# A depthwise 3x3 convolution with power-of-two weights: quantising the weights of channels 48 to 383 on GpSimd

## The chip, the cores and the metric

The kernel runs on one core of a Trainium2 chip. A core has TensorE (matrix products; PE in the profile, PEld for its weight loads), VectorE (DVE), ScalarE (ACT), GpSimd (POOL) and SyncE (SP), each with an instruction queue of its own, and DMA engines that move data between HBM and SBUF. The engines run independently and wait for each other by semaphores. The metric is the device time of one execution in microseconds, lower is better; the kernel before takes 777.81 us, the median of three runs (777.61 to 778.19).

## The reference

The input x is fp32 of 32 images, 384 channels, 56 x 56 pixels; the weight is 384 x 1 x 3 x 3. x is rounded down to a grid of 2^-16 and clipped, every weight becomes a signed power of two, and a depthwise convolution (each channel with its own 3x3 kernel) follows.

```
xq    = clip(floor(x / 2**-16) * 2**-16, -2**15, 2**15 - 1)
shift = clip(round(log2(abs(w) + 1e-45)), -14, 0)
wq    = sign(w) * 2**shift              # then w + (wq - w)
out   = conv(xq, wq, padding 1, one group per channel)
```

## The kernel before

Work goes by tiles of three channels: 128 tiles, each with all 32 images of its channels laid out as a line of pixels that is cut into blocks of 128 along the partitions. The nine taps of a channel then become a band: two 128x128 matrices of weights, with which TensorE multiplies the blocks. An output tile is 128 x 2442 floats, an input tile 128 x 2444.

Per tile: SyncE loads x into one of eight buffers `xb` (L99; it waits for `lo_made`, that is for ScalarE's `low_part` of eight tiles before). The scaling (`shift`) is split, VectorE has 1984 columns (L215), ScalarE 460 (L118). VectorE makes the upper part `hi` in fp16 (L224) and the rest (L231), ScalarE the lower part `lo` in fp16 (L126), VectorE clips it (L238). TensorE convolves `hi` and `lo` with the bands, in two halves (L283). ScalarE moves each half from PSUM to `ob` (L134) and issues the store (L141); there are five `ob` buffers.

The bands of eight tiles (a group) are made while the group before is convolved, an eighth of them in each tile: TensorE spreads the quantised weights `wd` by products with a matrix of ones (L267), ScalarE moves the result into `bands` (L146). The first group is made at the start, in eight rounds that alternate between TensorE and ScalarE, ahead of tile 0's `low_part` in ScalarE's order.

The weights are quantised by VectorE in `quantise_weights` (L187 to L209) on 72 partitions: two bit operations find the magnitude `wa` and its power of two `wp`, eight more instructions round it, clip it, give it its sign, and eight write `wd`. After each of the first ten VectorE waits for it. The function is called twice: at the start for the first 48 channels (`EARLY`, two groups), ahead of everything else on VectorE, and for channels 48 to 383 at the end of VectorE's turn of tile 7. VectorE's order in a turn t is `shift(t+1)`, `rest(t)`, `high_part(t+1)`, `clip_low(t-1)`. TensorE waits for the second `wd_ready` at tile 8, where the bands of the third group begin (L299). GpSimd has no work of the program's.

Of the kernel before, what the change touches and what calls it, by code (L numbers as in the profile page):

```python
# [5 lines left out]
B, C, H, W = 32, 384, 56, 56  # L6
# [12 lines left out]
TILES = C // CH  # L19
TOUT = CH * OUT_BLOCKS  # L20
TIN = TOUT + 2
STEP = 8
GROUPS = TILES // STEP
GROUP = STEP * CH
EARLY = 2 * GROUP
BAND = 2 * P
BATCH = BAND // STEP
JOIN = 8
# [10 lines left out]
UNIT = 2.0 ** -24 / GRID  # L39
# [5 lines left out]
SHIFT_MIN = -14  # L45
SQRT2_UP = 1.41421366


def conv_kernel(nc, x_dram, w_dram, ones_dram, spread_dram, out_dram):
    fp32, fp16, i32 = mybir.dt.float32, mybir.dt.float16, mybir.dt.int32  # L50
    ALU, ACT = mybir.AluOpType, mybir.ActivationFunctionType

    ctx = ExitStack()
    with ctx:
        def sb(name, shape, dt):
            return ctx.enter_context(nc.sbuf_tensor(name, shape, dt))

        def sem(name):
            return ctx.enter_context(nc.semaphore(name))
# [7 lines left out]
        spread = sb("spread", [BUILD_K, JOIN], fp32)  # L67
        wd = sb("wd", [BUILD_K, JOIN, C], fp16)
        w0 = sb("w0", [BUILD_K, C], fp32)
        wa = sb("wa", [BUILD_K, C], fp32)  # L70
        wp = sb("wp", [BUILD_K, C], fp32)
        wg = sb("wg", [BUILD_K, C], fp32)
# [6 lines left out]
        spread_in = sem("spread_in")  # L79
        stored = [sem(f"stored{i}") for i in range(OB)]  # L80
        w_step = sem("w_step")
        wd_ready = sem("wd_ready")
        x_shifted = sem("x_shifted")
        act_shifted = sem("act_shifted")
        hi_ready = sem("hi_ready")
# [8 lines left out]
        block = ctx.enter_context(nc.Block())  # L94

        @block.sync
        def _(sp):
            def load(t):
                sp.dma_start(xb[:, t % XB, :], x_dram[t * P:(t + 1) * P, :]).then_inc(x_in[t % XB], 16)  # L99

            sp.dma_start(w0[:, :], w_dram).then_inc(w_in, 16)
            for t in range(XB):
                load(t)
            for t in range(XB, TILES):

                sp.wait_ge(lo_made, t - XB + 1)
                load(t)

            for s in range(OB):
                sp.wait_ge(stored[s], 16 * len(range(s, TILES, OB)))  # L110
# [65 lines left out]

        @block.vector
        def _(dve):
            steps = [0]

            def step(ins):

                steps[0] += 1
                ins.then_inc(w_step, 1)
                dve.wait_ge(w_step, steps[0])

            def quantise_weights(some):  # L187

                w, a, p, g = w0[:, some], wa[:, some], wp[:, some], wg[:, some]
                step(nc.vector.tensor_scalar(a.bitcast(i32), w.bitcast(i32), 0x7FFFFFFF, None, ALU.bitwise_and))  # L190
                step(nc.vector.tensor_scalar(p.bitcast(i32), a.bitcast(i32), 0x7F800000, None, ALU.bitwise_and))

                step(nc.vector.scalar_tensor_tensor(g, p, SQRT2_UP, a, ALU.mult, ALU.is_le))  # L193
                step(nc.vector.scalar_tensor_tensor(g, g, 1.0, p, ALU.add, ALU.mult))  # L194

                step(nc.vector.tensor_scalar(p, g, 2.0 ** SHIFT_MIN, 1.0, ALU.max, ALU.min))

                step(nc.vector.tensor_scalar(g, w, 0.0, None, ALU.is_lt))
                step(nc.vector.scalar_tensor_tensor(a, w, 0.0, g, ALU.is_gt, ALU.subtract))  # L199
                step(nc.vector.tensor_tensor(g, a, p, ALU.mult))  # L200

                step(nc.vector.tensor_tensor(a, g, w, ALU.subtract))  # L202
                step(nc.vector.tensor_tensor(p, w, a, ALU.add))

                dve.wait_ge(spread_in, 16)
                for j in range(JOIN):
                    last = nc.vector.tensor_scalar(wd[:, j, some], p, spread[:, j:j + 1], 1 / UNIT, ALU.mult,  # L207
                                                   ALU.mult)
                last.then_inc(wd_ready, 1)  # L209

            def shift(t):

                x = xb[:, t % XB, 0:ON_DVE]
                dve.wait_ge(x_in[t % XB], (t // XB + 1) * 16)
                nc.vector.tensor_scalar(x, x, UNIT, QUARTER, ALU.mult, ALU.subtract).then_inc(x_shifted, 1)  # L215

            def high_part(t):

                dve.wait_ge(x_shifted, t + 1)
                dve.wait_ge(act_shifted, t + 1)  # L220
                if t >= HB:

                    dve.wait_ge(sums_ready, (t + 1 - HB) * 2)  # L223
                nc.vector.tensor_scalar(hi[:, t % HB, :], xb[:, t % XB, :], -HI_LIMIT, HI_LIMIT, ALU.max,  # L224
                                        ALU.min).then_inc(hi_ready, 1)

            def rest(t):

                x = xb[:, t % XB, :]
                dve.wait_ge(hi_ready, t + 1)  # L230
                nc.vector.scalar_tensor_tensor(x, hi[:, t % HB, :], -TO_HALF_GRID, x, ALU.add,  # L231
                                               ALU.subtract).then_inc(rest_ready, 1)

            def clip_low(t):

                part = lo[:, t % LB, :]
                dve.wait_ge(lo_made, t + 1)
                nc.vector.tensor_scalar(part, part, LO_LOWEST, LO_HIGHEST, ALU.max, ALU.min).then_inc(lo_ready, 1)  # L238


            dve.wait_ge(w_in, 16)
            quantise_weights(slice(0, EARLY))
            shift(0)
            high_part(0)
            for t in range(TILES):
                if t + 1 < TILES:
                    shift(t + 1)
                rest(t)
                if t + 1 < TILES:
                    high_part(t + 1)  # L250
                if t > 0:
                    clip_low(t - 1)
                if t == STEP - 1:

                    quantise_weights(slice(EARLY, C))
            clip_low(TILES - 1)

        @block.tensor
        def _(pe):
            def build_bands(group, i):  # L260

                if group > 0 or i > 0:

                    pe.wait_ge(bands_ready, group * STEP + i)
                for n in range(PRODUCTS):
                    at = BAND - JOIN - i * BATCH - n * JOIN
                    last = nc.tensor.matmul(  # L267
                        band_ps[:, n, 0:JOIN * GROUP].rearrange("p (j c) -> p j c", c=GROUP),
                        ones[:, at:at + P], wd[:, :, group * GROUP:(group + 1) * GROUP], start=True, stop=True)
                last.then_inc(band_sums, 1)  # L270

            def convolve(t, h):

                if t > 0:

                    pe.wait_ge(evicted, (t - 1) * 2 + h + 1)
                parts = hi[:, t % HB, :], lo[:, t % LB, :]
                for c in range(CH):
                    for side in range(2):
                        band = bands[:, t // STEP % 2, t % STEP * CH + c, side * P:(side + 1) * P]  # L280
                        first = c * OUT_BLOCKS + h * HALF + 1 - side
                        for k in range(2):
                            last = nc.tensor.matmul(sums[:, h, c, 0:HALF], band, parts[k][:, first:first + HALF],  # L283
                                                    start=(side == 0 and k == 0), stop=(side == 1 and k == 1))
                last.then_inc(sums_ready, 1)


            pe.wait_ge(ones_in, 16)
            pe.wait_ge(wd_ready, 1)
            for i in range(STEP):  # L290
                build_bands(0, i)
            for t in range(TILES):
                if t % STEP == 0:

                    pe.wait_ge(bands_ready, (t // STEP + 1) * STEP)
                if t // STEP + 1 < GROUPS:
                    if t == STEP:

                        pe.wait_ge(wd_ready, 2)  # L299
                    build_bands(t // STEP + 1, t % STEP)  # L300
                pe.wait_ge(hi_ready, t + 1)
                pe.wait_ge(lo_ready, t + 1)
                for h in range(2):
                    convolve(t, h)
# [38 lines left out]
```

## Time and profile before

| | before |
|---|---|
| median of three runs | 777.81 us (777.61 to 778.19) |
| profiled execution | 778.43 us, span 776.6 us |
| VectorE busy | 750.1 us, 97% of the span |
| ScalarE busy | 719.4 us, 93% |
| TensorE busy | 604.2 us, 78% |
| GpSimd busy | 0.2 us, 4 instructions |
| DMA over the span | 320.97 MB, mean 413 GB/s |
| mean granted TensorE clock | 0.993 |

The span runs from the first to the last instruction of the one execution that the profiler recorded. Busy time is counted per engine, so the shares do not add up to one. The page also cuts the span into 40 equal slices of 19.4 us; in the DMA rate by slice the first slices, the fourth and fifth, and the last two lie below the others.

### The profile page before, as it was taken

How to read it: one execution, taken by the hardware profiler on the slowest of the kernel's cores; microseconds unless marked ns; L12 is line 12 of the kernel's file. 1: busy time of each engine (PE TensorE's matmuls, PEld its weight loads, DVE VectorE, ACT ScalarE, POOL GpSimd, SP SyncE). 2: the span in 40 equal slices, each digit the busy share in tenths (PEclk: the TensorE clock that was granted, in tenths of full speed). 3: DMA queues.
4: the chain of work that ended last, by engine and by line, in shares of the span. 5: the costliest groups of instructions: out<-in, count | busy, mean ns of one | idle time of the engine just before them, and what ended most of it. 6: DMA issues, size and time to landing. Idle time of an engine off the chain costs nothing.

```text
span 776.6 us, 9168 instructions
## 1 busy us (share of the span) xinstructions
PE 604.2 (78%) x3584; PEld 335.8 (43%) x3584; DVE 750.1 (97%) x548; ACT 719.4 (93%) x641; POOL 0.2 (0%) x4
## 2 busy tenths in 40 slices
PE   3685888787887887877878878878887788788776
PEld 1342444444444444444444444444444444444333
DVE  7799999999999999999999999999999999999992
ACT  4895999999999999999999999999999999999995
POOL 0000000000000000000000000000000000000000
PEclk9998999999999999999999999999999999999999
DMA  9998999999999999999999999999999999999976
GB/s 367 375 406 337 374 425 426 427 426 428 426 428 426 427 426 426 427 425 427 427 427 426 426 426 427 426 428 427 426 427 426 426 427 426 428 426 428 426 319 279
DMA packets 37158, 320.97 MB, mean 413 GB/s; under 512 B 4204, under 2 KB 4348, under 8 KB 4348
## 3 DMA queue, kind: packets, MB, share of 16 engines
q1 hardware_dynamic: 18516, 160.29, 49.4%
q10 hardware_dynamic: 18600, 160.10, 49.0%
q8 instruction: 28, 0.46, 0.2%
q14 instruction: 14, 0.11, 0.0%
HBM read 160.34 MB, written 160.04 MB: 413 GB/s over the span
## 4 chain that ended last, share of the span: by engine, by line
DMA 34%; ACT 32%; DVE 29%; PE 3%; issue 1%; DVEq 0%; ACTq 0%
DMA out_rows<-ob 33%; DVE xb L231 24%; ACT lo L126 23%; ACT xb L118 5%; DVE xb L215 3%; ACT ob L134 3%; PE sums L283 2%; ACT bands L146 1%; PE band_ps L267 1%; DMA ones<-ones_rows 1%; DVE hi L224 1%; DVEq L223 0%; DVE wd L207 0%; DVE lo L238 0%; ACTq L152 0%
## 5 line engine op out<-in xcount | busy, mean ns | idle before, releaser
L283 PE MATMUL sums<-hi,bands 128*128 128x407 f16 x1536 | 518.0, 337 | 151.7 <-DVE hi L224 98.1
L283 PE MATMUL sums<-lo,bands 128*128 128x407 f16 x1536 | 518.0, 337 | 0.0
L231 DVE SCALAR_TENSOR_TENSOR xb<-hi,xb 128x2444 f32<-128x2444 f16 x128 | 344.6, 2692 | 0.0
L134 ACT ACTIVATE ob<-sums 128x1221 f32<-128x1221 f32 x256 | 303.0, 1185 | 24.1 <-DMA out_rows<-ob 15.8
L126 ACT ACTIVATE lo<-xb 128x2444 f16<-128x2444 f32 x128 | 286.7, 2240 | 16.0 <-DVE xb L231 7.3
L283 PEld LDWEIGHTS sums<-hi,bands 128*128 128x128 f16 x1536 | 149.9, 98 | 294.6 <-DVE hi L224 122.3
L283 PEld LDWEIGHTS sums<-lo,bands 128*128 128x128 f16 x1536 | 149.7, 97 | 104.1 <-issue 1.5
L224 DVE TENSOR_SCALAR hi<-xb 128x2444 f16<-128x2444 f32 x128 | 182.0, 1422 | 6.5 <-ACT xb L118 5.0
L215 DVE TENSOR_SCALAR xb<-xb 128x1984 f32<-128x1984 f32 x128 | 151.1, 1180 | 0.7 <-DMA xb<-x_rows 0.7
L146 ACT ACTIVATE bands<-band_ps 128x768 f16<-128x768 f32 x128 | 103.2, 806 | 6.1 <-PE band_ps L267 6.1
L238 DVE TENSOR_SCALAR lo<-lo 128x2444 f16<-128x2444 f16 x128 | 100.5, 785 | 2.5 <-ACT lo L126 2.5
L118 ACT ACTIVATE xb<-xb 128x460 f32<-128x460 f32 x128 | 73.7, 576 | 4.3 <-DMA xb<-x_rows 4.3
L267 PE MATMUL band_ps<-wd,ones 72*128 72x192 f16 x512 | 66.2, 253 | 14.6 <-ACT bands L146 7.3
L267 PEld LDWEIGHTS band_ps<-wd,ones 72*128 72x128 f16 x512 | 47.0, 99 | 35.7 <-ACT bands L146 10.2
L207 DVE TENSOR_SCALAR wd<-wp,spread 72x48 f16<-72x48 f32 (+1 forms) x16 | 3.8, 312 | 0.1
L190 DVE TENSOR_SCALAR wa<-w 72x48 int32<-72x48 int32 (+1 forms) x2 | 0.5, 249 | 3.3 <-DMA w<-w_rows 3.3
L118 ACT ACT_TABLE_LOAD x1 | 1.3, 1283 | 1.7 <-issue 1.7
L202 DVE TENSOR_TENSOR wa<-wg,w 72x48 f32<-72x48 f32 (+1 forms) x2 | 0.7, 356 | 0.1
L193 DVE SCALAR_TENSOR_TENSOR wg<-wp,wa 72x48 f32<-72x48 f32 (+1 forms) x2 | 0.7, 355 | 0.1
L199 DVE SCALAR_TENSOR_TENSOR wa<-w,wg 72x48 f32<-72x48 f32 (+1 forms) x2 | 0.7, 354 | 0.1
L200 DVE TENSOR_TENSOR wg<-wa,wp 72x48 f32<-72x48 f32 (+1 forms) x2 | 0.7, 354 | 0.1
L194 DVE SCALAR_TENSOR_TENSOR wg<-wg,wp 72x48 f32<-72x48 f32 (+1 forms) x2 | 0.7, 354 | 0.1
(8 smaller groups left out, 2.6 us busy)
## 6 DMA issues: line engine op xcount, KB each, us to landing
xb<-x_rows SPq DMA_DIRECT2D x128, 1222.0 KB, 18.6
out_rows<-ob ACTq DMA_DIRECT2D x128, 1221.0 KB, 18.4
w<-w_rows SPq DMA_DIRECT2D x1, 108.0 KB
ones<-ones_rows ACTq DMA_DIRECT2D x1, 54.0 KB
spread<-spread_rows ACTq DMA_DIRECT2D x1, 2.2 KB
```

Source lines behind the costliest of these rows:

```text
L118: nc.scalar.activation(x, x, ACT.Copy, scale=UNIT, bias=-QUARTER).then_inc(act_shifted, 1)
L126: nc.scalar.activation(lo[:, t % LB, :], xb[:, t % XB, :], ACT.Copy, scale=-BELOW_ONE, bias=-TO_HALF_GRID).then_inc(lo_made, 1)
L134: nc.scalar.activation(ob[:, t % OB, :].rearrange("p (c n) -> p c n", c=CH)[:, :, h * HALF:(h + 1) * HALF], sums[:, h, :, 0:HALF], ACT.Cop ...
L146: nc.scalar.activation(bands[:, group % 2, :, i * BATCH:(i + 1) * BATCH].rearrange("p c (n j) -> p c n j", n=PRODUCTS), band_ps[:, :, 0:JO ...
L193: step(nc.vector.scalar_tensor_tensor(g, p, SQRT2_UP, a, ALU.mult, ALU.is_le))
L207: last = nc.vector.tensor_scalar(wd[:, j, some], p, spread[:, j:j + 1], 1 / UNIT, ALU.mult, ALU.mult)
L215: nc.vector.tensor_scalar(x, x, UNIT, QUARTER, ALU.mult, ALU.subtract).then_inc(x_shifted, 1)
L224: nc.vector.tensor_scalar(hi[:, t % HB, :], xb[:, t % XB, :], -HI_LIMIT, HI_LIMIT, ALU.max, ALU.min).then_inc(hi_ready, 1)
L231: nc.vector.scalar_tensor_tensor(x, hi[:, t % HB, :], -TO_HALF_GRID, x, ALU.add, ALU.subtract).then_inc(rest_ready, 1)
L238: nc.vector.tensor_scalar(part, part, LO_LOWEST, LO_HIGHEST, ALU.max, ALU.min).then_inc(lo_ready, 1)
L267: last = nc.tensor.matmul(band_ps[:, n, 0:JOIN * GROUP].rearrange("p (j c) -> p j c", c=GROUP), ones[:, at:at + P], wd[:, :, group * GROUP ...
L283: last = nc.tensor.matmul(sums[:, h, c, 0:HALF], band, parts[k][:, first:first + HALF], start=(side == 0 and k == 0), stop=(side == 1 and ...
```

## The change

VectorE makes the two bit operations for all 384 channels at the start, each once, and counts them with a new semaphore `w_bits`. It goes on with the rest of the quantising for the first 48 channels, as before. GpSimd, which gets a program of its own, waits for `w_bits` and then does the rest for channels 48 to 383, on the same buffers' other columns. VectorE's call at tile 7 goes. Where VectorE had one instruction with a scalar and two tensors, GpSimd has two, so its list has eleven instructions, with a wait after each, and eight that write `wd`. TensorE waits at tile 8 for GpSimd's `wd_late_ready` in place of the second `wd_ready`.

```diff
--- before.py
+++ after.py
@@ -79,7 +79,10 @@
         spread_in = sem("spread_in")
         stored = [sem(f"stored{i}") for i in range(OB)]
         w_step = sem("w_step")
+        w_bits = sem("w_bits")
+        w_pool_step = sem("w_pool_step")
         wd_ready = sem("wd_ready")
+        wd_late_ready = sem("wd_late_ready")
         x_shifted = sem("x_shifted")
         act_shifted = sem("act_shifted")
         hi_ready = sem("hi_ready")
@@ -176,19 +179,17 @@
 
         @block.vector
         def _(dve):
-            steps = [0]
-
-            def step(ins):
-
-                steps[0] += 1
-                ins.then_inc(w_step, 1)
-                dve.wait_ge(w_step, steps[0])
-
             def quantise_weights(some):
+                steps = [0]
+
+                def step(ins):
+
+                    steps[0] += 1
+                    ins.then_inc(w_step, 1)
+                    dve.wait_ge(w_step, steps[0])
 
                 w, a, p, g = w0[:, some], wa[:, some], wp[:, some], wg[:, some]
-                step(nc.vector.tensor_scalar(a.bitcast(i32), w.bitcast(i32), 0x7FFFFFFF, None, ALU.bitwise_and))
-                step(nc.vector.tensor_scalar(p.bitcast(i32), a.bitcast(i32), 0x7F800000, None, ALU.bitwise_and))
+                dve.wait_ge(w_bits, 2)
 
                 step(nc.vector.scalar_tensor_tensor(g, p, SQRT2_UP, a, ALU.mult, ALU.is_le))
                 step(nc.vector.scalar_tensor_tensor(g, g, 1.0, p, ALU.add, ALU.mult))
@@ -239,6 +240,11 @@
 
 
             dve.wait_ge(w_in, 16)
+            nc.vector.tensor_scalar(wa[:, :].bitcast(i32), w0[:, :].bitcast(i32), 0x7FFFFFFF, None,
+                                    ALU.bitwise_and).then_inc(w_bits, 1)
+            dve.wait_ge(w_bits, 1)
+            nc.vector.tensor_scalar(wp[:, :].bitcast(i32), wa[:, :].bitcast(i32), 0x7F800000, None,
+                                    ALU.bitwise_and).then_inc(w_bits, 1)
             quantise_weights(slice(0, EARLY))
             shift(0)
             high_part(0)
@@ -250,10 +256,44 @@
                     high_part(t + 1)
                 if t > 0:
                     clip_low(t - 1)
-                if t == STEP - 1:
-
-                    quantise_weights(slice(EARLY, C))
             clip_low(TILES - 1)
+
+        @block.gpsimd
+        def _(pool):
+            def quantise_weights(some):
+                steps = [0]
+
+                def step(ins):
+
+                    steps[0] += 1
+                    ins.then_inc(w_pool_step, 1)
+                    pool.wait_ge(w_pool_step, steps[0])
+
+                w, a, p, g = w0[:, some], wa[:, some], wp[:, some], wg[:, some]
+                pool.wait_ge(w_bits, 2)
+
+                step(nc.gpsimd.tensor_scalar(g, p, SQRT2_UP, None, ALU.mult))
+                step(nc.gpsimd.tensor_tensor(a, a, g, ALU.subtract))
+                step(nc.gpsimd.tensor_scalar(g, a, 0.0, 1.0, ALU.is_ge, ALU.add))
+                step(nc.gpsimd.tensor_tensor(g, g, p, ALU.mult))
+
+                step(nc.gpsimd.tensor_scalar(p, g, 2.0 ** SHIFT_MIN, 1.0, ALU.max, ALU.min))
+
+                step(nc.gpsimd.tensor_scalar(g, w, 0.0, None, ALU.is_lt))
+                step(nc.gpsimd.tensor_scalar(a, w, 0.0, None, ALU.is_gt))
+                step(nc.gpsimd.tensor_tensor(a, a, g, ALU.subtract))
+                step(nc.gpsimd.tensor_tensor(g, a, p, ALU.mult))
+
+                step(nc.gpsimd.tensor_tensor(a, g, w, ALU.subtract))
+                step(nc.gpsimd.tensor_tensor(p, w, a, ALU.add))
+
+                pool.wait_ge(spread_in, 16)
+                for j in range(JOIN):
+                    last = nc.gpsimd.tensor_scalar(wd[:, j, some], p, spread[:, j:j + 1], 1 / UNIT, ALU.mult,
+                                                   ALU.mult)
+                last.then_inc(wd_late_ready, 1)
+
+            quantise_weights(slice(EARLY, C))
 
         @block.tensor
         def _(pe):
@@ -296,7 +336,7 @@
                 if t // STEP + 1 < GROUPS:
                     if t == STEP:
 
-                        pe.wait_ge(wd_ready, 2)
+                        pe.wait_ge(wd_late_ready, 1)
                     build_bands(t // STEP + 1, t % STEP)
                 pe.wait_ge(hi_ready, t + 1)
                 pe.wait_ge(lo_ready, t + 1)
```

## Rows read from the trace of the kernel before

**Rows 1.** The page's part 1: busy us, share of the span, instruction count.

```profile
PE 604.2 (78%) x3584; PEld 335.8 (43%) x3584; DVE 750.1 (97%) x548; ACT 719.4 (93%) x641; POOL 0.2 (0%) x4
```

**Rows 2.** Timeline of GpSimd, one of four: start us, us, line, instruction.

```profile
0.33 0.10 POOL L332 MEMSET const-uint8-127<- 128x1 uint8 x1
```

**Rows 3.** Waits of VectorE in the whole span: us in total, times, longest.

```profile
DVE hi L224 <- ACT xb L118: 5.0, 2, 4.6
...
DVE lo L238 <- ACT lo L126: 2.5, 1, 2.5
DVE xb L215 <- DMA xb<-x_rows: 0.7, 2, 0.4
```

**Rows 4.** Stretches: us, busy by engine (instructions), TensorE clock, DMA share, GB/s.

```profile
50.00:56.00 6.00, 4.88 (x32) 2.75 (x30) 6.00 (x6) 5.94 (x6) 0.00 (x0) 1.00 1.01 428
...
68.00:74.00 6.00, 0.58 (x2) 0.28 (x3) 6.00 (x5) 2.70 (x3) 0.00 (x0) 0.63 0.52 220
74.00:80.00 6.00, 6.00 (x31) 3.22 (x30) 6.00 (x5) 4.57 (x5) 0.00 (x0) 0.80 0.87 337
80.00:86.00 6.00, 5.24 (x33) 2.76 (x31) 6.00 (x6) 6.00 (x7) 0.00 (x0) 1.00 0.93 301
86.00:92.00 6.00, 5.05 (x31) 2.72 (x30) 6.00 (x5) 6.00 (x7) 0.00 (x0) 1.00 1.01 389
98.00:198.00 100.00, 80.93 (x490) 45.83 (x488) 100.00 (x70) 98.00 (x88) 0.00 (x0) 1.00 1.01 427
677.00:737.00 60.00, 47.07 (x279) 25.50 (x276) 59.28 (x41) 55.66 (x51) 0.00 (x0) 1.00 1.01 427
```

**Rows 5.** Timeline of VectorE around the quantising at tile 7.

```profile
60.35 0.32 DVE L190 TENSOR_SCALAR wa<-w 72x336 int32<-72x336 int32 x1
...
61.06 0.51 DVE L193 SCALAR_TENSOR_TENSOR wg<-wp,wa 72x336 f32<-72x336 f32 x1
...
62.14 0.33 DVE L196 TENSOR_SCALAR wp<-wg 72x336 f32<-72x336 f32 x1
...
65.03 2.52 DVE L207 TENSOR_SCALAR wd<-wp,spread 72x336 f16<-72x336 f32 x8
67.47 1.18 DVE L215 TENSOR_SCALAR xb<-xb 128x1984 f32<-128x1984 f32 x1
68.58 2.69 DVE L231 SCALAR_TENSOR_TENSOR xb<-hi,xb 128x2444 f32<-128x2444 f16 x1
...
74.34 2.69 DVE L231 SCALAR_TENSOR_TENSOR xb<-hi,xb 128x2444 f32<-128x2444 f16 x1
```

**Rows 6.** Timeline of VectorE at the start; brackets: idle before, releaser.

```profile
3.29 0.18 DVE L190 TENSOR_SCALAR wa<-w 72x48 int32<-72x48 int32 x1 [3.29 <-DMA w<-w_rows]
...
3.72 0.20 DVE L193 SCALAR_TENSOR_TENSOR wg<-wp,wa 72x48 f32<-72x48 f32 x1
3.96 0.20 DVE L194 SCALAR_TENSOR_TENSOR wg<-wg,wp 72x48 f32<-72x48 f32 x1
...
5.59 1.33 DVE L207 TENSOR_SCALAR wd<-wp,spread 72x48 f16<-72x48 f32 x8
...
16.46 2.70 DVE L231 SCALAR_TENSOR_TENSOR xb<-hi,xb 128x2444 f32<-128x2444 f16 x1
23.71 1.43 DVE L224 TENSOR_SCALAR hi<-xb 128x2444 f16<-128x2444 f32 x1 [4.55 <-ACT xb L118]
```

**Rows 7.** Timeline of VectorE late in the run.

```profile
717.00 2.70 DVE L231 SCALAR_TENSOR_TENSOR xb<-hi,xb 128x2444 f32<-128x2444 f16 x1
...
722.95 2.70 DVE L231 SCALAR_TENSOR_TENSOR xb<-hi,xb 128x2444 f32<-128x2444 f16 x1
```

**Rows 8.** Timeline of TensorE at the start, the first band products.

```profile
7.27 0.82 PE L267 MATMUL band_ps<-wd,ones 72*128 72x192 f16 x4 [7.27 <-DMA ones<-ones_rows]
```

**Rows 9.** The page's part 5, ScalarE: count, busy us, mean ns.

```profile
L146 ACT ACTIVATE bands<-band_ps 128x768 f16<-128x768 f32 x128 | 103.2, 806 | 6.1 <-PE band_ps L267 6.1
...
L118 ACT ACTIVATE xb<-xb 128x460 f32<-128x460 f32 x128 | 73.7, 576 | 4.3 <-DMA xb<-x_rows 4.3
```

## The prediction

> **What bounds the kernel now.** I read the engine shares first, then VectorE's waits, then the stretches, then the two places that the change touches. VectorE is busy 97% of the span and ScalarE 93%; GpSimd does four fills and nothing else [rows 1, 2]. VectorE's waits come to a few microseconds, nearly all of them before the steady loop: 4.6 us is the one long one [rows 3]. So VectorE runs a tile every 5.76 us (the two L231 of tiles 8 and 9) without a gap [rows 5]. The DMA queues are the second bound, and a close one: from 98 us on they move 427 GB/s [rows 4]. One tile reads 1.2513 MB and writes 1.2503 MB (128 rows of 2444 and of 2442 floats), which at 427 GB/s takes 5.86 us, 0.1 us more than VectorE. So the transfers fall behind slowly, and near the end the tiles come at the transfers' pace: two L231 are 5.95 us apart at 717 us [rows 7].
>
> The stall at tile 7 stands out in both bounds. VectorE spends 60.35 to 67.47 us, 7.12 us, on the late weights [rows 5], and the DMA rate falls behind it: 220, 337, 301, 389 GB/s in four stretches of 6 us [rows 4]. Against 427 these lack 2.91 + 1.26 + 1.77 + 0.53 = 6.5 us of transfer.
>
> **What the change removes.** VectorE's 18 instructions at tile 7 go, 7.12 us. Not all of it stays gained. In the present run the transfers start to fall behind for good only after the stall, at about tile 13; without it they do so from about tile 6, where 428 GB/s are reached already [rows 4]. So the late regime starts some seven tiles earlier, and seven tiles at up to 5.95 - 5.76 = 0.19 us [rows 5, 7] give back up to 1.3 us. That leaves 5.8 us; the transfer count above gives 6.5 us. I take 6.0. TensorE also loses its pause of that place, behind which its granted clock was 0.63 and 0.80 of full speed for two stretches [rows 4] (of its two levels, 1.2 and 2.4 GHz, that is a mixture); TensorE is not the bound, so this is at nothing, its cover being the VectorE time of the same tile.
>
> **What it adds to VectorE's start.** The two bit operations now run over 384 columns in place of 48. Two of them take 3.72 - 3.29 = 0.43 us at 48 columns [rows 6] and 61.06 - 60.35 = 0.71 us at 336 [rows 5], so about 0.76 us at 384, 0.33 us more. The early weights are finished at 5.59 + 1.33 = 6.92 us [rows 6], but TensorE's first band matmul waits for the DMA of `ones` until 7.27 us [rows 8], so 0.3 us are hidden and nearly nothing is left. What waits behind them is the whole start, so if that cover shrinks, all of the 0.33 us counts. The new waits on `w_bits` are on operations just finished, at nothing.
>
> **What it adds on GpSimd.** 19 instructions on 72x336 elements: six with two tensor inputs, five with one, and eight that write `wd`. GpSimd's queue holds nothing behind them, and SP's queue is not passed. They start at about 4 us and have to be finished when TensorE comes to the bands of tile 8's turn, after tile 7's convolution. That needs VectorE's clip of tile 7, in the tile turn that now starts at about 60.35 us, so the deadline is past 66 us. 62 us for 19 small instructions: alone they are hidden by far.
>
> Their duration is not in this trace; its GpSimd rows are fills of one element in 0.10 us [rows 2]. Lower bound: VectorE's own times for the same shapes, 0.33 us for one input, 0.51 us for two [rows 5], 2.52 / 8 = 0.315 us for `wd` [rows 5], in sum 5 x 0.33 + 6 x 0.51 + 2.52 = 7.2 us. Upper bound: 1.18 us each, the time of VectorE's shift on six times the elements [rows 5], 22.4 us. I take ScalarE's rows, an engine with a simple stream: 0.58 us (460 elements) for one input, and 0.81 us (768 elements, near twice 336) for two [rows 9]. Sum: 13 x 0.58 + 6 x 0.81 = 12.4 us.
>
> The Trainium skill's page "GPSIMD Engine Reference", section "Elementwise — side-by-side cycle accounting", has an fp32 add of 2048 elements at 4497 ns on GpSimd and 2293 ns on VectorE. By that ratio the two-input ones here would take about 1.0 us in place of 0.81, an estimate, and the sum would be 1.1 us higher; no run shown here has such an instruction.
>
> **The disputed term: what GpSimd's instructions do to VectorE's.** No row has both at work. What rows do show is how VectorE works in the loop: a one-input instruction takes 1.18 us for 1984 elements, 0.60 ns each, the two-input one 2.69 us for 2444, 1.10 ns each [rows 5]. So with one input it takes elements at about twice the pace, as if it used for the one tensor the way that otherwise serves the second. If GpSimd has to come to SBUF by that same way, then each of its instructions keeps VectorE waiting, and the work is still in VectorE's time, only elsewhere. VectorE has no idle moment after 23.71 us to hide it in. I hold this for the likeliest, since the shift, in the loop, shows that pace and the rest, its longest instruction, reads two tensors.
>
> The Trainium skill says so outright: "SBUF — State Buffer", section "Who interferes with whom", has VectorE and GpSimd share one pair of ports as an exclusive lock held for a whole instruction, taken by VectorE's two-port modes and by its instructions with two SBUF inputs. No run shown here tests it; by it the sum is the next one, without it the first rival's.
>
> The sum in that case. Between the bit operations and the end of the early weights VectorE has 8 + 8 small instructions. GpSimd has a semaphore wait after each of its first eleven, so I let it in once for two of VectorE's: eight of its instructions, five with one input and three with two, 5 x 0.58 + 3 x 0.81 = 5.3 us. All of this delays the first band matmul, and with it everything. Then VectorE has seven long instructions up to rest(1), at 16.46 us, and after them idles 4.55 us for ScalarE's shift of tile 2, which comes late because of the chain of band builds [rows 6, 8]; with its waits of 0.7 us for the first loads [rows 3] some 5.2 us are free. GpSimd's next seven, 3 x 0.81 + 4 x 0.58 = 4.75 us, go there at no cost. The last four, 2.3 us, fall into the gapless loop. Each of the twelve that cost also breaks the overlap with which VectorE starts an instruction some 0.07 us before the one ahead has ended (68.58 against 67.47 + 1.18) [rows 5]: 0.8 us. Cost 5.3 + 2.3 + 0.8 = 8.4 us; change 8.4 - 6.0 = +2.4 us. With the lower prices the same steps give 3.2 + 1.3 - 6.0 = -1.5 us; with 1.18 us for each, 8 x 1.18 = 9.4 us come first, 5.2 us are hidden, and of the 22.4 us another 7.8 us fall into the loop, about +12 us with the lost overlap.
>
> The profiled execution took 778.43 us (span 776.6 us, 1.8 us around it), 0.6 us above the median of 777.81 us; on the median +2.4 us is **780.2 us**.
>
> **Rivals.** *GpSimd disturbs nobody.* Then the 6.0 us stay: 771.8 us (771.0 to 772.4). For it: GpSimd is idle for the whole run and the deadline is far. Against it: VectorE's two streams, above. The point that decides is whether VectorE's shift or rest lengthens while GpSimd is busy. *GpSimd goes in between every two small instructions of VectorE at the start.* Then sixteen of the nineteen, 12.4 - 3 x 0.58 = 10.7 us, and 16 x 0.07 = 1.1 us, come ahead of the first band matmul, and the idle 4.55 us hide only the rest: +5.8 us, 783.6 us. It decides if GpSimd is back after each instruction within VectorE's 0.2 us. *VectorE keeps GpSimd out.* If back-to-back VectorE never lets it in, GpSimd has only the gap before 23.71 us and TensorE waits at tile 8, as VectorE then does behind it; five to eight of the nineteen would be left, 3 to 6 us with the pause, near no change: 776 to 778 us.
>
> **How the numbers follow.** Forecast 0.50, undisturbed 0.30, all at the start 0.12, kept out 0.03, the high prices 0.05. About 0.2% (1.56 us) is what a measurement of this kernel can tell from no change, that is 776.3 to 779.4 us. The forecast's own range, 776 to 784 us, gives 0.04 faster, 0.16 same and 0.30 slower. Faster: 0.30 + 0.04 = 0.34; same: 0.16 + 0.03 = 0.19; slower: 0.30 + 0.12 + 0.05 = 0.47. The range has to take in the undisturbed case and the one with all at the start: 771.0 to 785.0 us, leaving out the high prices and little else.
>
> **What will show it.** VectorE's early steps, 0.24 us apart now, should come 0.4 to 1 us apart, and the first band matmul at about 13 us in place of 7.27 [rows 6, 8]. GpSimd's rows should be 0.6 to 0.8 us and alternate with VectorE's. The 7.12 us at tile 7 should be gone and the DMA rate there stay near 427 GB/s. If the first band matmul stays at 7.3 us and the loop's tiles at 5.76 us from 23.7 us on, the forecast is wrong and the first rival holds. GpSimd instructions of over 1 us each, or finished after 60 us, would make the cost larger than reckoned.

## The result and the profile after

The changed kernel takes **774.82 us** (median of six runs, 774.4 to 774.97), the kernel before 778.0 us (six runs, 777.61 to 779.38). The ratio is 0.9952, 95% interval 0.9942 to 0.9963: 0.5% faster, some 3.2 us. The forecast was 780.2 us and slower. The changed kernel's profiled execution took 774.79 us, its span is 773.0 us.

The page's shares, and four stretches, the second and third at the place of the old stall, which answer to [rows 1, 4] (length; busy us and instructions of TensorE, its weight loads, VectorE, ScalarE and GpSimd; TensorE clock, DMA share, GB/s):

```profile
PE 602.5 (78%) x3584; PEld 335.8 (43%) x3584; DVE 748.5 (97%) x530; ACT 720.6 (93%) x641; POOL 42.9 (6%) x23
```

```profile
32.00:38.00 6.00, 5.63 (x35) 3.04 (x34) 6.00 (x5) 6.00 (x7) 6.00 (x3) 1.00 0.49 163
68.00:74.00 6.00, 4.88 (x33) 2.79 (x30) 6.00 (x5) 5.88 (x6) 0.00 (x0) 1.00 1.02 425
74.00:80.00 6.00, 4.79 (x30) 2.63 (x28) 6.00 (x5) 5.88 (x6) 0.00 (x0) 1.00 1.01 428
98.00:198.00 100.00, 80.60 (x486) 45.75 (x487) 100.00 (x71) 97.89 (x89) 0.00 (x0) 1.00 1.01 427
```

The hole at tile 7 is gone: 425 and 428 GB/s where 220 and 337 stood, and TensorE keeps its full granted clock there. But GpSimd is busy for 42.9 us, not for 12, and at 32 us the transfers sink to 163 GB/s, where before they had 266:

```profile
32.00:38.00 6.00, 5.11 (x32) 2.70 (x31) 6.00 (x5) 6.00 (x6) 0.00 (x0) 1.00 0.77 266
```

GpSimd's timeline (start us, us, line, instruction; those in a row with the same line are merged):

```profile
3.88 1.07 POOL L275 TENSOR_SCALAR wg<-wp 72x336 f32<-72x336 f32 x1 [3.44 <-DVE wp L246]
5.03 0.95 POOL L276 TENSOR_TENSOR wa<-wa,wg 72x336 f32<-72x336 f32 x1
6.07 1.50 POOL L277 TENSOR_SCALAR wg<-wa 72x336 f32<-72x336 f32 x1
7.65 2.22 POOL L278 TENSOR_TENSOR wg<-wg,wp 72x336 f32<-72x336 f32 x1
...
12.92 4.14 POOL L282 TENSOR_SCALAR wg<-w 72x336 f32<-72x336 f32 x1
...
21.81 0.89 POOL L285 TENSOR_TENSOR wg<-wa,wp 72x336 f32<-72x336 f32 x1
...
24.74 22.78 POOL L292 TENSOR_SCALAR wd<-wp,spread 72x336 f16<-72x336 f32 x8
```

Between 21.81 and 24.74 us, where VectorE is idle, a two-input instruction takes 0.89 us. Beside a busy VectorE an instruction takes up to 4.14 us, and the eight writes of `wd` take 22.78 us. VectorE's timeline at the start, which answers to [rows 6], and in the loop, to [rows 5]:

```profile
3.82 0.21 DVE L194 SCALAR_TENSOR_TENSOR wg<-wp,wa 72x48 f32<-72x48 f32 x1
4.06 0.35 DVE L195 SCALAR_TENSOR_TENSOR wg<-wg,wp 72x48 f32<-72x48 f32 x1
...
4.66 0.32 DVE L199 TENSOR_SCALAR wg<-w 72x48 f32<-72x48 f32 x1
...
5.26 0.78 DVE L201 TENSOR_TENSOR wg<-wa,wp 72x48 f32<-72x48 f32 x1
...
6.31 0.35 DVE L204 TENSOR_TENSOR wp<-w,wa 72x48 f32<-72x48 f32 x1
6.70 1.32 DVE L208 TENSOR_SCALAR wd<-wp,spread 72x48 f16<-72x48 f32 x8
...
24.79 1.43 DVE L225 TENSOR_SCALAR hi<-xb 128x2444 f16<-128x2444 f32 x1 [3.81 <-ACT xb L121]
...
38.74 1.06 DVE L239 TENSOR_SCALAR lo<-lo 128x2444 f16<-128x2444 f16 x1
39.72 1.17 DVE L216 TENSOR_SCALAR xb<-xb 128x1984 f32<-128x1984 f32 x1
40.82 2.96 DVE L232 SCALAR_TENSOR_TENSOR xb<-hi,xb 128x2444 f32<-128x2444 f16 x1
43.70 1.42 DVE L225 TENSOR_SCALAR hi<-xb 128x2444 f16<-128x2444 f32 x1
...
47.11 2.96 DVE L232 SCALAR_TENSOR_TENSOR xb<-hi,xb 128x2444 f32<-128x2444 f16 x1
...
51.34 0.78 DVE L239 TENSOR_SCALAR lo<-lo 128x2444 f16<-128x2444 f16 x1
...
53.15 2.69 DVE L232 SCALAR_TENSOR_TENSOR xb<-hi,xb 128x2444 f32<-128x2444 f16 x1
```

At the start four of the small instructions lengthen: 0.35 for 0.20, 0.32 for 0.18, 0.78 and 0.35 for 0.20 us, 1.0 us in sum. The early weights end at 6.70 + 1.32 = 8.02 us. VectorE's wait for ScalarE's shift shrinks from 4.55 to 3.81 us. In the loop, while GpSimd writes `wd`, each tile has one rest of 2.96 us for 2.69 and one clip of 1.06 for 0.78, so a tile takes 6.3 us (40.82 to 47.11); from 51.34 us on both are back. Shift and high part keep their 1.17 and 1.42 us. So each of the eight writes of `wd` costs VectorE 0.27 us, although GpSimd itself spends 1.8 to 4.2 us on it.

The chain of the first bands starts later, as [rows 8] show it for before:

```profile
8.35 0.82 PE L307 MATMUL band_ps<-wd,ones 72*128 72x192 f16 x4 [8.35 <-DMA ones<-ones_rows]
```

That is 1.1 us later than 7.27. The releaser named is again the load of `ones`, so in this execution some 0.2 us of it are the load's; in the repeat of the changed kernel below the weights end at 8.82 us and the product starts right behind them, at 8.97.

**Where the time went.** I cut both spans at the same events: the start of tile 0's `low_part` (before 20.90, after 21.98 us), of the rest of tile 16 (114.69, 110.78 us) and of tile 125 (746.64, 742.96 us). Up to the first the change loses 1.1 us. Between the first two it wins 93.79 - 88.80 = 5.0 us: 7.1 us of the stall less 2.1 us of lengthening. Between the last two, 109 tiles, it loses 632.18 - 631.95 = 0.2 us. What lies behind is equal within 0.1 us. In sum 3.7 us, by the spans 776.6 - 773.0 = 3.6 us.

### The profile page after: what moved, and what is told of

It is laid out like the page before. It is cut to its first block, busy times and chain, and to the rows that moved or that the text cites. A ratio compares the mean times of both kernels' runs of the same rounds, so it can differ in the third digit from the quotient of the medians.

```text
span 773.0 us, 9171 instructions
## 1 busy us (share of the span) xinstructions
PE 602.5 (78%) x3584; PEld 335.8 (43%) x3584; DVE 748.5 (97%) x530; ACT 720.6 (93%) x641; POOL 42.9 (6%) x23
## 4 chain that ended last, share of the span: by engine, by line
DMA 35%; ACT 31%; DVE 30%; PE 2%; issue 1%; DVEq 0%; ACTq 0%
DMA out_rows<-ob 34%; DVE xb L232 26%; ACT lo L129 24%; ACT xb L121 5%; DVE xb L216 3%; PE sums L323 2%; ACT ob L137 1%; ACT bands L149 1%; DMA ones<-ones_rows 1%; PE band_ps L307 1%; DVE hi L225 0%; DVEq L224 0%; DVE lo L239 0%; ACTq L155 0%; ACTq L128 0%
## 5 line engine op out<-in xcount | busy, mean ns | idle before, releaser
L225 DVE TENSOR_SCALAR hi<-xb 128x2444 f16<-128x2444 f32 x128 | 184.6, 1442 | 5.6 <-ACT xb L121 3.8
L216 DVE TENSOR_SCALAR xb<-xb 128x1984 f32<-128x1984 f32 x128 | 153.4, 1198 | 0.0
L239 DVE TENSOR_SCALAR lo<-lo 128x2444 f16<-128x2444 f16 x128 | 103.4, 808 | 2.5 <-ACT lo L129 2.5
L292 POOL TENSOR_SCALAR wd<-wp,spread 72x336 f16<-72x336 f32 x8 | 22.8, 2863 | 0.1
L282 POOL TENSOR_SCALAR wg<-w 72x336 f32<-72x336 f32 x1 | 4.1, 4139 | 0.1
L280 POOL TENSOR_SCALAR wp<-wg 72x336 f32<-72x336 f32 x1 | 2.9, 2882 | 0.1
L284 POOL TENSOR_TENSOR wa<-wa,wg 72x336 f32<-72x336 f32 x1 | 2.6, 2636 | 0.1
L278 POOL TENSOR_TENSOR wg<-wg,wp 72x336 f32<-72x336 f32 x1 | 2.2, 2222 | 0.1
L283 POOL TENSOR_SCALAR wa<-w 72x336 f32<-72x336 f32 x1 | 1.9, 1867 | 0.1
```

What stands on the lines that cost most here:

```text
L282: step(nc.gpsimd.tensor_scalar(g, w, 0.0, None, ALU.is_lt))
L292: last = nc.gpsimd.tensor_scalar(wd[:, j, some], p, spread[:, j:j + 1], 1 / UNIT, ALU.mult, ALU.mult)
```

## The experiments

The theory from these rows, **A**: VectorE is held only while GpSimd streams its elements, some 0.27 us for 336 elements of one input, not for the whole instruction; what falls into VectorE's idle time is free. Rival **B**: a fixed price for each GpSimd instruction. Rival **C**: only what lies ahead of the first band product costs. Rival **D**: any access of GpSimd holds VectorE, whether it reads or writes. Five further kernels do without GpSimd.

All runs cut at the same events, as differences from the kernel before in us, each from one profiled execution (sums of the unrounded parts); the last column is the median time of each kernel's runs:

| run | up to `low_part` 0 | to rest 16 | to rest 125 | sum | time |
|---|---|---|---|---|---|
| changed kernel | +1.1 | -5.0 | +0.2 | -3.7 | 774.82 |
| the same again | +1.7 | -5.3 | +0.2 | -3.3 | 774.96 |
| writes in halves | +0.8 | -5.1 | -0.5 | -4.8 | 773.63 |
| the same again | +0.8 | -5.1 | -0.3 | -4.6 | 773.78 |
| GpSimd after the early weights | -0.1 | -1.9 | -0.9 | -3.0 | 776.0 |
| only the bit operations early | -0.1 | -0.7 | -0.2 | -1.1 | 777.68 |
| all early on VectorE | +3.7 | -7.1 | +0.8 | -2.6 | 775.73 |
| late weights in VectorE's wait | +0.3 | -5.5 | +0.9 | -4.3 | 774.07 |
| the same, bits early | -0.2 | -5.7 | +0.7 | -5.1 | 773.33 |
| the same, five writes spread | -0.1 | -5.6 | +0.3 | -5.4 | 772.7 |

**Writes in halves.**

```diff
                 for j in range(JOIN):
-                    last = nc.gpsimd.tensor_scalar(wd[:, j, some], p, spread[:, j:j + 1], 1 / UNIT, ALU.mult,
-                                                   ALU.mult)
+                    for part in range(2):
+                        cols = slice(EARLY + part * 168, EARLY + (part + 1) * 168)
+                        last = nc.gpsimd.tensor_scalar(wd[:, j, cols], wp[:, cols], spread[:, j:j + 1], 1 / UNIT,
+                                                       ALU.mult, ALU.mult)
```

> Each of GpSimd's eight writes of wd is split into two of 168 columns. In the changed kernel such an instruction lengthened one VectorE instruction by 0.27 us (rest 2.96 for 2.69, clip 1.06 for 0.78). Theory A, VectorE waits only while GpSimd streams its elements: sixteen lengthenings of about 0.14 us, the same 2.2 us in sum, and the same time as the changed kernel, 774.8 us. Rival B, a fixed price for each GpSimd instruction: sixteen of 0.27 us, 4.3 us in sum, and 2.2 us more, 777.0 us.

Measured 773.63 us, ratio 0.9941 (0.9929 to 0.9954). VectorE's timeline of this kernel in the loop:

```profile
32.58 1.31 DVE L216 TENSOR_SCALAR xb<-xb 128x1984 f32<-128x1984 f32 x1
33.81 2.68 DVE L232 SCALAR_TENSOR_TENSOR xb<-hi,xb 128x2444 f32<-128x2444 f16 x1
36.42 1.55 DVE L225 TENSOR_SCALAR hi<-xb 128x2444 f16<-128x2444 f32 x1
37.90 0.78 DVE L239 TENSOR_SCALAR lo<-lo 128x2444 f16<-128x2444 f16 x1
```

The shift has 1.31 us for 1.18 and the high part 1.55 for 1.42; rest and clip are as before. Two lengthenings of 0.13 us in a tile, with 168 columns, where 336 gave 0.27: the price goes by the elements, B falls. In sum it is the same 2.1 us. That the kernel is 1.2 us faster than the changed one was not expected: 0.3 us come from the start, where both kernels have the same instructions, 0.7 us from the stretch up to tile 125 (the table). It is taken up with the repeat below.

**GpSimd after the early weights.**

```diff
                 pool.wait_ge(w_bits, 2)
+                pool.wait_ge(wd_ready, 1)
```

> GpSimd waits for VectorE's early weights before it starts. Theory A: the early chain gets back the 1.08 us by which it was late (first ScalarE band move at 8.2 us in place of 9.20), but the four GpSimd instructions that ran beside it come later; those that find no idle VectorE time cost 0.27 us for each input. Three or four of them do, about 1 us, so the time stays at 774.3 to 775.2 us. Rival C, only what lies ahead of the first band product costs, and the rest is hidden: 1.08 us less, 773.7 us.

Measured 776.0 us (774.86 to 777.26), ratio 0.997 (0.9959 to 0.9981). The profiled execution was one of the faster, 775.52 us, so this kernel's row in the table shows more gain than the 2.1 us between the medians. TensorE's first band product and VectorE's instructions around tile 2:

```profile
7.15 0.80 PE L308 MATMUL band_ps<-wd,ones 72*128 72x192 f16 x4 [7.15 <-DMA ones<-ones_rows]
```

```profile
23.57 1.43 DVE L225 TENSOR_SCALAR hi<-xb 128x2444 f16<-128x2444 f32 x1 [2.92 <-ACT xb L121]
24.92 1.05 DVE L239 TENSOR_SCALAR lo<-lo 128x2444 f16<-128x2444 f16 x1
25.89 1.88 DVE L216 TENSOR_SCALAR xb<-xb 128x1984 f32<-128x1984 f32 x1
27.69 3.39 DVE L232 SCALAR_TENSOR_TENSOR xb<-hi,xb 128x2444 f32<-128x2444 f16 x1
31.00 2.12 DVE L225 TENSOR_SCALAR hi<-xb 128x2444 f16<-128x2444 f32 x1
33.04 1.48 DVE L239 TENSOR_SCALAR lo<-lo 128x2444 f16<-128x2444 f16 x1
...
35.54 2.96 DVE L232 SCALAR_TENSOR_TENSOR xb<-hi,xb 128x2444 f32<-128x2444 f16 x1
```

The start comes back, 7.15 us for 8.35, so GpSimd's presence did delay it. But the work now lies in the loop: shift, rest, high part and clip of one tile are each lengthened by 0.7 us (1.88, 3.39, 2.12, 1.48), where GpSimd's two-input instructions run. C falls. I had reckoned with about 1 us for three or four instructions that find no idle time; four with two inputs cost 0.7 us each, 2.8 us, which is why it is slower than my range. One of GpSimd's instructions with one input and an fp32 output runs here while VectorE is idle, and takes 1.05 us:

```profile
21.93 1.05 POOL L283 TENSOR_SCALAR wg<-w 72x336 f32<-72x336 f32 x1
```

**40 more GpSimd instructions: one input, fills, two inputs.** One execution each. They change nothing of the output.

```diff
                 last.then_inc(wd_late_ready, 1)
+                for _ in range(40):
+                    step(nc.gpsimd.tensor_scalar(g, p, 1.0, None, ALU.mult))
```

The second has `nc.gpsimd.memset(g, 0.0)` in its place, the third `nc.gpsimd.tensor_tensor(g, p, w, ALU.add)`.

> Behind its last write of wd GpSimd runs 40 more instructions with one input (72x336 fp32), each waited for; their output is used by nobody. Theory A, VectorE is held while GpSimd reads, 0.27 us per 336 elements of one input: 40 lengthenings of 0.27 us, 10.8 us, at two in a tile, so twenty more tiles at 6.3 us in place of 5.76. The late stretch of slow tiles, 3.8 us too long in the changed kernel, then starts some twenty tiles later and shrinks to about 0.8 us: 774.8 + 10.8 - 3.0 = 782.6 us. If the lengthening came from the writes of wd in fp16, or from the start alone, there is none: 774.8 us.

> The same 40 instructions as fills, which read nothing and write the same 72x336 elements. Theory A (reading holds VectorE): no lengthening behind the last write of wd, tiles at 5.76 us, 774.8 us. Rival D (any GpSimd access to SBUF does): tiles at 6.3 us for twenty tiles, 782.6 us.

> The same 40 instructions with two inputs of 72x336 each. In the run that starts GpSimd after the early weights such instructions lengthened VectorE's by 0.69 us. Theory A, the hold goes by the elements read: 0.55 to 0.69 us each, 22 to 28 us in sum, less 3 us or so of the late stretch: 794 to 800 us, with tiles of 6.9 to 7.1 us. If the hold goes by the instruction: 0.27 us each and 782.6 us, as with one input.

Measured 787.27, 776.71 and 801.27 us. VectorE's timelines of one tile, in this order, and GpSimd's in the second:

```profile
57.26 1.69 DVE L225 TENSOR_SCALAR hi<-xb 128x2444 f16<-128x2444 f32 x1
58.87 1.04 DVE L239 TENSOR_SCALAR lo<-lo 128x2444 f16<-128x2444 f16 x1
59.83 1.44 DVE L216 TENSOR_SCALAR xb<-xb 128x1984 f32<-128x1984 f32 x1
61.19 2.69 DVE L232 SCALAR_TENSOR_TENSOR xb<-hi,xb 128x2444 f32<-128x2444 f16 x1
```

```profile
60.56 2.68 DVE L232 SCALAR_TENSOR_TENSOR xb<-hi,xb 128x2444 f32<-128x2444 f16 x1
63.17 1.67 DVE L225 TENSOR_SCALAR hi<-xb 128x2444 f16<-128x2444 f32 x1
64.76 1.05 DVE L239 TENSOR_SCALAR lo<-lo 128x2444 f16<-128x2444 f16 x1
65.73 1.44 DVE L216 TENSOR_SCALAR xb<-xb 128x1984 f32<-128x1984 f32 x1
```

```profile
61.01 2.11 POOL L296 MEMSET wg<- 72x336 f32 x5
```

```profile
63.96 1.88 DVE L216 TENSOR_SCALAR xb<-xb 128x1984 f32<-128x1984 f32 x1
65.76 3.39 DVE L232 SCALAR_TENSOR_TENSOR xb<-hi,xb 128x2444 f32<-128x2444 f16 x1
69.08 2.12 DVE L225 TENSOR_SCALAR hi<-xb 128x2444 f16<-128x2444 f32 x1
71.12 1.49 DVE L239 TENSOR_SCALAR lo<-lo 128x2444 f16<-128x2444 f16 x1
```

One input: three lengthenings of 0.26 us in a tile of 6.55 us, and none of the rest. The 40 start from 46.1 to 173.0 us, one each 3.25 us, so two in a tile: each costs 0.39 us and not 0.27. Theory A, "while it reads", is too narrow. The fills show why: they read nothing, and yet shift, high part and clip lengthen by 0.25 us each in their four tiles, while the rest keeps 2.68 us and the fills beside it run unhindered at 0.38 us. So writing holds VectorE's one-input instructions, and not its two-input one. Rival D holds for the former. In the one-input run one of the two instructions in a tile ends 0.3 us after VectorE's shift (61.59 against 61.27 us), beside the rest, which it does not lengthen. If reading and writing hold VectorE once each, and a write beside the rest holds nothing, two instructions give the three lengthenings; this is argued, as no run separates the reads from the writes. The expectation of D was reckoned with a hold for each fill, 10.8 us; as most of them slip in beside the rest, nine or so in a tile, it is 0.25 us three times in each of four tiles, 3 us.

Two inputs: each of the four instructions lengthens by 0.7 us, a tile takes 8.56 us, and the 40 start from 46.2 to 130.0 us, four in a tile. So the hold grows with the number of inputs, as A had it, but 0.7 us is more than twice 0.27; 801.27 us is 1.3 us above the range.

The Trainium skill, "SBUF — State Buffer", section "Who interferes with whom", has VectorE's two-input instructions contend only with GpSimd instructions that read; the rest beside the fills agrees (2.68 us for 2.69). That whichever of the two issues first holds the shared pair for its whole instruction, as the Trainium skill's same section has it, does not agree, and the measurement decides: a write of `wd` costs VectorE 0.27 us, and it takes 0.55 us by itself (the shortest in the repeat of the changed kernel, line 292: minimum, median, maximum in ns).

```profile
L292 POOL TENSOR_SCALAR wd<-wp,spread x8: 547/2092/4242, 24.8 to 41.8; 72x336 f16<-72x336 f32 x8
```

**Only the bit operations early.** GpSimd is left out; the two operations leave `quantise_weights`, and the other sixteen instructions stay on VectorE at tile 7.

```diff
...
             dve.wait_ge(w_in, 16)
+            step(nc.vector.tensor_scalar(wa[:, :].bitcast(i32), w0[:, :].bitcast(i32), 0x7FFFFFFF, None, ALU.bitwise_and))
+            step(nc.vector.tensor_scalar(wp[:, :].bitcast(i32), wa[:, :].bitcast(i32), 0x7F800000, None, ALU.bitwise_and))
             quantise_weights(slice(0, EARLY))
```

> Only the two bit operations are moved to the start, for all 384 channels on VectorE; the other sixteen late instructions stay on VectorE at tile 7. By the durations: 0.71 us less at tile 7, 0.33 us more at the start, of which up to 0.3 us lie behind the load of the ones: 0.4 to 0.7 us less than before, 777.4 to 777.7 us. The rest of the change's 3.2 us is then GpSimd's part.

Measured 777.68 us (776.78 to 779.54) against 777.93 us, ratio 0.9997 (0.9987 to 1.0007): 0.25 us less, where 0.4 to 0.7 were expected, and not to be told from no change. By its profile the start is not later (-0.1 us), so the 0.33 us of the wider bit operations are hidden, and the stall is 0.7 us shorter. So nearly all of the change's 3.2 us is GpSimd's part.

**All early on VectorE; late weights in VectorE's wait.** No GpSimd. The first calls `quantise_weights(slice(0, C))` at the start and has no call at tile 7, the second moves the late call:

```diff
                 rest(t)
+                if t == 1:
+                    quantise_weights(slice(EARLY, C))
...
-                if t == STEP - 1:
-
-                    quantise_weights(slice(EARLY, C))
```

> No GpSimd: VectorE quantises all 384 channels at the start, none at tile 7. By the durations at 48 and 336 columns the early part is 3.6 us longer, of which 0.3 us lie behind the load of the ones, so the chain of the first bands is 3.3 us late and 7.1 us at tile 7 are saved: 3.5 us less than before, 774.4 us. If the place of the work does not matter and only VectorE's total does, the saving is 18 fixed parts of instructions, 7.1 - 3.6 = 3.5 us, the same; if the early delay is hidden, 771 us.

> No GpSimd: VectorE does the late weights after rest(1), in the 4.55 us for which it waits for ScalarE, in place of tile 7. If that wait is free time, 4.55 of the 7.1 us vanish and 2.6 us remain: 4.2 to 4.5 us less than before, 773.5 to 773.8 us, better than the change. If the wait is not free (the transfers set the pace there), no gain over the change, 774.8 us or more.

Measured 775.73 us (ratio 0.9965, 0.9952 to 0.9979) and 774.07 us (0.9945, 0.9932 to 0.9957). The first is 1.3 us, the second 0.3 us slower than expected. At the start 3.7 us of delay count in full, where 3.3 were reckoned. In the wait, most of the 7.1 us vanish:

```profile
23.23 2.52 DVE L207 TENSOR_SCALAR wd<-wp,spread 72x336 f16<-72x336 f32 x8
25.67 1.42 DVE L224 TENSOR_SCALAR hi<-xb 128x2444 f16<-128x2444 f32 x1
```

The high part of tile 2 follows the last write at once, at 25.67 us. Both kernels lose 0.8 to 0.9 us up to tile 125, which I had not reckoned.

**The changed kernel and the halves again, and two faster ones.** The third has the bit operations early and the other sixteen in VectorE's wait; the fourth puts only three writes of `wd` there and one each behind VectorE's clip in turns 2 to 6 (`write_wd` makes one write):

```diff
...
                 if t > 0:
                     clip_low(t - 1)
+                if 2 <= t < 7:
+                    last = write_wd(slice(EARLY, C), t + 1)
+                    if t == 6:
+                        last.then_inc(wd_ready, 1)
```

> The changed kernel once more, beside the next three on the same chip: 774.8 us, tiles of 6.3 us while GpSimd writes wd, slow tiles late in the run from about tile 101 on.

> GpSimd's writes of wd in halves once more. If what VectorE loses by GpSimd in one tile decides when the transfers become the bound, it is faster than the change, as the same 2.2 us are spread over eight tiles in place of four and the late slow tiles begin some five tiles later (0.7 to 0.9 us less): 773.6 to 774.1 us. If the earlier difference came from the chip and the start alone, 774.8 us.

> No GpSimd: VectorE makes the two bit operations for all channels at the start and the other sixteen late instructions after rest(1), where it waits for ScalarE. Against the run with all eighteen in that place (774.07 us) 0.71 us leave the place that is too small for them, and the 0.33 us at the start are hidden behind the load of the ones: 773.4 us. If the place is no longer too small after all, the same time, 774.1 us.

> As the one before, but only three of the eight writes of wd stand in VectorE's wait and the other five behind the clips of tiles 2 to 6, one in each, 0.28 us each. If early VectorE time is cheaper where it is spread (the transfers' late bound starts later), 773.0 us, the fastest so far; if all VectorE time after 24 us counts alike, the same as the one before or 0.5 us more, 773.4 to 774.0 us.

Measured 774.96 us (ratio 0.9953, 0.994 to 0.9967), 773.78 us (0.9942, 0.993 to 0.9954), 773.33 us (0.9934, 0.9921 to 0.9946) and 772.7 us (0.9925, 0.9913 to 0.9938). The changed kernel and the halves repeat to 0.15 us; the halves' advantage is 1.2 us both times. By the table 0.3 and 0.9 us of it lie in the start, where the two kernels do not differ. The changed kernel's later start in the repeat comes from GpSimd's fourth instruction, one with two inputs: here it runs beside the early writes of `wd`, which take 2.04 us for 1.32.

```profile
7.42 0.90 POOL L278 TENSOR_TENSOR wg<-wg,wp 72x336 f32<-72x336 f32 x1
```

```profile
6.78 2.04 DVE L208 TENSOR_SCALAR wd<-wp,spread 72x48 f16<-72x48 f32 x8
```

The last is the fastest of all, 5.6 us below the kernel before of the same runs (778.25 us); its slowest run, 773.03 us, lies just above the fastest of the third, 772.88. The table shows what the spreading does: the third and the fourth are equal up to tile 16, but the third loses 0.7 us up to tile 125 and the fourth 0.3. The slow tiles (over 5.85 us) begin at tile 98 in the third, at 101 in the fourth and in the changed kernel, at 106 and 104 with the halves, at 103 before: the longer VectorE is slowed early, the later the transfers become the bound. These places are measured; that the transfers' lag is what carries it from tile 10 to tile 100 is argued from their rate, not shown by a run of its own.

## Why the prediction was wrong

The forecast was 2.4 us slower, and the kernel became 3.2 us faster: the work on GpSimd cost 1.1 + 2.1 = 3.2 us where 8.4 were reckoned.

- *What the change removes.* 7.12 us predicted; 7.1 us went (12.89 us between the rests of tiles 7 and 8 before, 5.76 after). The give-back of up to 1.3 us came to 0.2 us in the change. The step assumed that the late regime begins as soon as VectorE is undisturbed, but GpSimd slowed VectorE up to tile 6 itself. In the kernels without GpSimd, whose loop is undisturbed from tile 2 on, it is 0.7 to 0.9 us.
- *The bit operations at the start.* Right: hidden (first band product at 7.15 us with them and without GpSimd beside them, 7.27 before).
- *GpSimd alone.* The prices taken were 0.58 us for one input and 0.81 for two. With VectorE idle a write of `wd` takes 0.55 us and a two-input instruction 0.89, near these; a one-input instruction with an fp32 output takes 1.05 us. By these durations the list alone needs some 15 us, not 12.4, still far from the deadline; beside VectorE it was finished at 47.5 us, ahead of 66.
- *GpSimd holds VectorE.* That they hold it was right: rows with both at work show it in every kind of VectorE instruction. **The failed step is the price:** "each of its instructions keeps VectorE waiting" was put down at the whole instruction, 0.58 or 0.81 us, with 0.07 us for the lost overlap on top. Measured: 0.27 us for one that writes `wd`. Two inputs cost 0.7 us where they met a busy VectorE in the loop, near the price, but in the change only one of the six lay beside the early weights, and the other five cost nothing. The lower bound for it, VectorE's own time of 0.315 us, was already above the truth; I had taken the hold to be at least VectorE's work, and no row supported that. The 0.07 us did not come either: in the loop VectorE still starts 0.08 us before the lengthened instruction ahead has ended (43.70 against 40.82 + 2.96). The sum at the low prices, -1.5 us, had left this term out; with it, it is -0.7 us.
- *How many cost.* Predicted eight ahead of the early weights' end, seven hidden, four in the loop. Measured: three (four in the repeat), then the fourth to the eleventh by 24.7 us, and all eight writes of `wd` in the loop. In us: 5.3 + 0.6 predicted at the start, 1.1 measured; 2.3 + 0.3 in the loop, 2.1 measured. The loop's sum came out by two errors that cancel, twice the count at less than half the price.
- *The idle 4.55 us.* Right in kind: eight instructions went there at no cost, one more than predicted, and VectorE's wait shrank to 3.81 us.
- *Rivals and signs.* "Disturbs nobody" (771.8 us, chance 0.30) is wrong in its mechanism; the result lies between it and the forecast, and inside the range of 771.0 to 785.0 us. With the measured holds the sum would have been 1.1 + 2.1 - 7.1 + 0.2 = -3.7 us. One sign misled: GpSimd instructions of over 1 us were to mean a larger cost. Most took 1 to 4.2 us, and the cost was smaller, as they held VectorE for only a part of that time.

What stays open: why an instruction with one input costs 0.39 us with an fp32 output and a wait behind it, and 0.27 us with the fp16 output of `wd` and no wait (the account above, of one hold for reading and one for writing, is not shown); and why GpSimd's fourth instruction came beside the early weights in one execution of the changed kernel and behind them in another, so that the start took 1.7 and 1.1 us at nearly the same total time.

## What to carry to other kernels

When work moves to an engine whose instructions hold up the busy one, price two times: what it takes there, and for how long it holds the other; here these were 0.55 and 0.27 us for a write of `wd`, and only the second counts while the deadline is far. Bound the second from below by much less than the work itself. And look first for idle time on the engine that has the work already: VectorE's wait for ScalarE at the start held most of it, and the last kernel, without GpSimd, is 2 us faster than the change.

## What the runs showed of the hardware

- 72x336 elements on GpSimd beside VectorE: one input 0.27 us of hold (fp16 output; 0.39 on average with fp32 output and a wait behind each), two inputs 0.7 us, a fill 0.25 us on one-input VectorE instructions and nothing on the two-input one; with 168 columns 0.13 us.
- GpSimd's own instructions stretch far more than they hold: a write of `wd` takes 0.55 us alone, up to 4.24 us beside VectorE's long ones. In the loop of the change each of the eight ends 0.33 us after the end of a shift or of a high part, that is at every second VectorE instruction; the fills beside the rest keep their 0.38 us.
- At the start, where VectorE waits for each small instruction, GpSimd got in with three instructions beside VectorE's sixteen, and held it for 1.0 us in the changed kernel's first profile; in the repeat it got in with four.
